# A four-layer graph network: message rows fetched a turn ahead, and twelve row places with paired one-hots in two reductions

### What does this kernel compute?

```python
# layer 0: mean of the edge rows by src, then three dense layers with batch norm
sums = segment_sum(edge_attr, src); cnt = segment_sum(ones, src)
v_e = sums / maximum(cnt, 1)
# layer 1: mean of x[src] by dst, then one dense layer
agg = segment_sum(x[src], dst) / maximum(degree, 1)
# layer 2: a message per edge type; mean by dst; dense, layer norm, gelu
msg_input = concatenate([x[src], x[dst]])
messages = (einsum(msg_input, Wmsg) + bmsg)[edge_type]
agg = segment_sum(messages, dst) / maximum(count, 1)
# layer 3: messages scaled by edge weight and degrees, summed by dst
out = segment_sum((x @ W)[row] * norm[:, None], col) + b
x = layernorm(x + layer(x))     # after each of the four
```

### What was edited?

Layer 2: GpSimd fetches the message rows of turn 0 before its first scatter, and those of turn i + 1 after its second and third scatter of turn i, into one of two buffers (the second lies over the lane lists, which are read no more). It scatters the fetched rows of turn i after its first scatter of turn i.

Target stages of layers 0 and 1: turns alternate between six even and six odd places (five of the odd ones in a free part of `big`), with semaphores of their own, so that a load may run twelve tiles ahead. ACT writes the target lanes of every tile to `dst_lane` (in layer 0 that is a second operation beside its copy, and it replaces an operation on GpSimd behind the stage). DVE makes the one-hots of two tiles at once from `dst_lane`, and waits for ACT (`kept`) instead of the load.

Source stages of layers 1 and 3: the source lanes are loaded tile by tile, and no longer three tiles at a time, and DVE waits for each.

```diff
+EVEN, ODD = (RR + 1) // 2, RR // 2
+
+
 def fills_before(stage, r):
-    return sum(RR for s in FILLS[:FILLS.index(stage)] if s[0] == "g" or r % LANE_SETS == 0)
+    return sum(EVEN if s in (("g", 0), ("g", 1)) else RR for s in FILLS[:FILLS.index(stage)] if s != ("s", 2) or r % LANE_SETS == 0)
...
-        fetched_rows = ring_raw[:, RING * BLK * ROW_G:(RING + 1) * BLK * ROW_G].rearrange("p (k w) -> p k w", k=BLK)
         assert (RING + 1) * BLK * ROW_G <= ARING * CB * ROW_A
+
+
+        def odd_rows(q, r):
+            n = BLK * (ROW_A if q == 0 else ROW_G)
+            if r == RING - 1:
+                return ring_raw[:, RING * n:(RING + 1) * n]
+            return B[:, 4 * COLS + r * n:4 * COLS + (r + 1) * n]
+        assert 4 * COLS + (RING - 1) * BLK * ROW_A <= GROUPS * D and (RING + 1) * BLK * ROW_A <= ARING * CB * ROW_A
+
+        assert TILES * BLK + 2 * RR * BLK <= 2 * COLS
+
+        def rows_of(q, r, odd=0):
+            return odd_rows(q, r) if odd else (slot_rows if q == 0 else node_rows)[:, r, :]
...
+        lane_lists = sb("lane_lists", [P, 2, TILES * BLK], BF16)
+        lanes, lanes_t = lane_lists[:, 0, :], lane_lists[:, 1, :]
+
+        fetched_rows = [v.rearrange("p (k w) -> p k w", k=BLK) for v in (
+            ring_raw[:, RING * BLK * ROW_G:(RING + 1) * BLK * ROW_G],
+            lane_lists[:, :, :].rearrange("p v n -> p (v n)").bitcast(F32)[:, 0:BLK * ROW_G])]
...
+        odd_in = edge_in[0:3] + [sem(f"odd_in{r}") for r in range(3, RING)]
+
+        def odd_before(q, r):
+            return (16 * ROUNDS if r < 3 else 0) + 16 * ODD * q
+
+
+        def wait_rows(eng, q, h, r, odd):
+            if odd:
+                eng.wait_ge(odd_in[r], h * 16 + (odd_before(q, r) + 16))
+            else:
+                eng.wait_ge(rows_in[r], h * 16 + (16 * fills_before(("g", q), r) + 16))
...
+            def load_turn(q, h, odd, free=True):
+                i = h * 2 + odd
+                at = loaded(at_blk, q, i, SP, MAXB)
+                for r in range(RING):
+                    if free:
+                        sp.wait_ge(products, i * RING + (q * TILES - RING + r + 1))
+                        sp.wait_ge(kept, i * RING + (q * TILES - RING + r + 1))
+                    sp.dma_start(rows_of(q, r, odd), (slots if q == 0 else gbuf)[bass.ds(at[r], P), :]).then_inc(
+                        (odd_in if odd else rows_in)[r], 16)
+
+            def load_wide(q):
+                for odd in range(2):
+                    load_turn(q, 0, odd, q > 0)
+                with sp.Fori(1, ODD) as h:
+                    for odd in range(2):
+                        load_turn(q, h, odd)
+                load_turn(q, ODD, 0)
...
             def load_lanes(layer, i):
                 wide = SPAN[layer]
-                for r in range(0, RING, LANE_SETS):
-                    n = min(LANE_SETS, wide - r)
+                step = LANE_SETS if layer == 2 else 1
+                for r in range(0, wide, step):
+                    n = min(step, wide - r)
                     if layer > 1 or not first_of(i):
                         sp.wait_ge(src_hots, i * wide + (GATHERED[layer] - wide + r + n))
                     sp.sem_inc(issued, 1)
-                    sp.dma_start(lane_bc[r // LANE_SETS][:, 0:n, :].rearrange("p r n -> p (r n)"),
+                    sp.dma_start(lane_bc[r // LANE_SETS][:, r % LANE_SETS:r % LANE_SETS + n, :].rearrange("p r n -> p (r n)"),
                                  lane_rows[int(layer == 2), bass.ds(i * (RING * BLK) + r * BLK, n * BLK), :].rearrange(
                                      "c n -> (c n)")[None, :].broadcast_to([P, n * BLK * P])).then_inc(rows_in[r], 16)
...
-            steps.link(pool.tensor_tensor(lane_f, key_s[:, :, :, P_SRC],
-                                          back[:, 0, :, None].broadcast_to([P, TILES, BLK]), ALU.add))
...
                     pool.indirect_dma_start(
-                        fetched_rows[:, k, 0:D], None, msg_rows,
+                        fetched_rows[i % 2][:, k, 0:D], None, msg_rows,
                         bass.IndirectOffsetOnAxis(fetch_list[:, i, k:k + 1], 0)).then_inc(fetched, 16)
 
                 def scatter_fetched(i):
@@ -698,25 +748,26 @@
                     pool.sem_inc(issued, 1)
                     pool.indirect_dma_start(
                         gbuf, bass.IndirectOffsetOnAxis(fetch_list[:, i, BLK:BLK + 1], 0),
-                        fetched_rows[:, :, :].rearrange("p k w -> p (k w)"), None,
+                        fetched_rows[i % 2].rearrange("p k w -> p (k w)"), None,
                         bounds_check=NBLK - 1, oob_is_err=False).then_inc(fetched_sent, 16)
 
                 if layer == 2:
                     pool.wait_ge(msgs_out, 16 * STEPS)
                     pool.sem_inc(issued, 1)
+                    for k in range(BLK):
+                        fetch_messages(0, k)
 
                     for i in range(RR):
                         for r in range(WIDE):
                             scatter_block(i, r)
-                            if r == 0 and i > 0:
-                                scatter_fetched(i - 1)
-                            if r == WIDE - 2 and i > 0:
+                            if r == 0:
+                                scatter_fetched(i)
+                            if r == 1 and 0 < i < RR - 1:
                                 pool.wait_ge(fetched_sent, 16 * i)
                                 pool.sem_inc(issued, 1)
-                            if r >= WIDE - 2:
+                            if r in (1, 2) and i < RR - 1:
                                 for k in range(2):
-                                    fetch_messages(i, 2 * (r - WIDE + 2) + k)
-                    scatter_fetched(RR - 1)
+                                    fetch_messages(i + 1, 2 * (r - 1) + k)
...
+            def keep_turn(q, h, odd):
+                i = h * 2 + odd
+                for r in range(RING):
+                    rows = rows_of(q, r, odd).rearrange("p (k w) -> p k w", k=BLK)
+                    wait_rows(act, q, h, r, odd)
+                    if q == 0:
+                        act.copy(pays[:, bass.ds(i * RING + r, 1), :].rearrange("p a (k w) -> p (a k) w", k=BLK),
+                                 rows[:, :, D:ROW_A])
+                    act.activation(dst_lane[:, bass.ds(i * (RING * BLK) + r * BLK, BLK)],
+                                   rows[:, :, D + P_SRC if q == 0 else AW],
+                                   ACT.Identity, bias=back[:, q, bass.ds(i * RING + r, 1)]).then_inc(kept, 1)
+
             def keep(q):
-                with act.Fori(0, RR) as i:
-                    for r in range(RING):
-                        act.wait_ge(rows_in[r], i * 16 + (16 * fills_before(("g", q), r) + 16))
-                        if q == 0:
-                            act.copy(pays[:, bass.ds(i * RING + r, 1), :].rearrange("p a (k w) -> p (a k) w", k=BLK),
-                                     slot_rows[:, r, :].rearrange("p (k w) -> p k w", k=BLK)[:, :, D:ROW_A]).then_inc(
-                                kept, 1)
-                        else:
-                            act.activation(dst_lane[:, bass.ds(i * (RING * BLK) + r * BLK, BLK)],
-                                           node_rows[:, r, :].rearrange("p (k w) -> p k w", k=BLK)[:, :, AW],
-                                           ACT.Identity, bias=back[:, 1, bass.ds(i * RING + r, 1)]).then_inc(kept, 1)
+                with act.Fori(0, ODD) as h:
+                    for odd in range(2):
+                        keep_turn(q, h, odd)
+                keep_turn(q, ODD, 0)
...
-                def one_round(i, beside=False):
+                def one_round(i, beside=False, h=None, odd=0):
                     for r in range(RING):
                         t = i * RING + r
-                        rows = (slot_rows if q == 0 else node_rows)[:, r, :].rearrange("p (k w) -> p k w", k=BLK)
+                        rows = rows_of(q, r, odd).rearrange("p (k w) -> p k w", k=BLK)
                         pe.wait_ge(hot_ready, t + (q * TILES + 1))
                         pe.wait_ge(added, t + (q * TILES + 1))
-                        pe.wait_ge(rows_in[r], i * 16 + (16 * fills_before(("g", q), r) + 16))
+                        wait_rows(pe, q, i if h is None else h, r, odd)
                         for j in range(BLK):
                             ins = pe.matmul(bank(r % 3, width), hots[:, r, j * P:(j + 1) * P], rows[:, j, 0:width],
                                             start=j == 0, stop=j == BLK - 1)
...
+                if q < 2:
+                    with pe.Fori(0, ODD) as h:
+                        for odd in range(2):
+                            one_round(h * 2 + odd, h=h, odd=odd)
+                    one_round(RR - 1, h=ODD)
+                    return
...
-                def one_hot(i, r):
-                    dve.wait_ge(products, i * RING + (q * TILES + r + 1))
-                    at = i * RING + r
```

(52 more changed lines are left out.)

### What does the profiler show before the change?

The page is one execution under the profiler, slowest core; times in us unless marked ns, Lnnn a source line. Parts: engine busy times, 40 slices in busy tenths (PEclk is TensorE's granted clock), DMA queues, the critical chain, the costliest instruction groups (busy, mean ns, idle before and its releaser), DMA issues.

```text
span 4039.8 us, 87622 instructions
## 1 busy us (share of the span) xinstructions
PE 2960.2 (73%) x22101; PEld 2580.3 (64%) x22102; DVE 2477.7 (61%) x6634; ACT 1087.2 (27%) x3283; POOL 1923.2 (48%) x1876
## 2 busy tenths in 40 slices
PE   7455444444368886776888799999879976877996
PEld 7232322222257756776887499999868866776885
DVE  6666666666667785333777644444447774334887
ACT  0111000000011144554222332222223037788003
POOL 3777777777710034775000067777744005774000
PEclk9999999999999998998999899999989988998998
DMA  5444444444467725776776244444457826776883
GB/s 189 147 142 141 145 147 142 142 144 148 130 193 235 235 68 187 268 272 202 242 234 182 105 158 158 160 161 160 133 167 223 250 74 222 264 275 202 266 265 119
DMA packets 431355, 736.72 MB, mean 182 GB/s; under 512 B 71749, under 2 KB 207566, under 8 KB 430270
## 3 DMA queue, kind: packets, MB, share of 16 engines
q1 hardware_dynamic: 336846, 498.35, 40.7%
q0 software_dynamic: 94448, 237.72, 16.2%
HBM read 486.89 MB, written 294.76 MB: 193 GB/s over the span
## 4 chain that ended last, share of the span: by engine, by line
POOL 28%; PE 20%; issue 19%; DMA 16%; DVE 8%; DVEq 3%; ACT 2%; SPq 2%; POOLq 1%; ACTq 0%
POOL slots L639 18%; PE ps L1205 11%; DMA gbuf<-ring_raw,to_blk 8%; POOL gbuf L687 6%; POOL ring_raw L692 3%; DMA ring_raw<-msg_rows,tables 3%; DMA ring_raw<-slots 2%; DMA ring_raw<-gbuf 2%; DVEq L424 2%; DVE hot_raw L1631 2%; PE ps L1084 2%; DVE hot_raw L1623 1%; PE ps L1242 1%; PE ps L1279 1%; SPq L424 1%
## 5 line engine op out<-in xcount | busy, mean ns | idle before, releaser
L1205 PE MATMUL ps<-ring_raw,hot_raw 128*128 128x128 f32 (+2 forms) x8256 | 1030.1, 282 | 191.8 <-DVE hot_raw L1623 128.8
L1205 PEld LDWEIGHTS ps<-ring_raw,hot_raw 128*128 128x128 f32 x8256 | 970.5, 193 | 262.6 <-DVE hot_raw L1623 95.0
L687 POOL DMA_INDIRECT gbuf<-ring_raw,to_blk x731 | 751.4, 1028 | 790.8 <-ACT ring_raw L841 431.3
L639 POOL DMA_INDIRECT slots<-ring_raw,idx_edges x782 | 763.6, 976 | 241.0 <-issue 241.0
L1231 PE MATMUL ps<-big,hot_raw 128*128 x5160 | 584.8, 276 | 21.7 <-ACT ring_raw L841 18.2
L1231 PEld LDWEIGHTS ps<-big,hot_raw 128*128 128x128 f32 x5160 | 579.0, 192 | 28.0 <-issue 27.7
L1119 PE MATMUL ps<-big 128*49 128x343 bf16 (+6 forms) x784 | 263.5, 489 | 405.2 <-DVE big L1519 403.9
L1119 PEld LDWEIGHTS ps<-big 128*49 128x49 bf16 x784 | 113.9, 159 | 547.8 <-DVE big L1519 313.6
L1641 DVE TENSOR_TENSOR big<-big,ps 128x128 f32 (+2 forms) x1032 | 295.3, 286 | 274.4 <-PE ps L1205 232.7
L841 ACT COPY ring_raw<-ps 128x512 f32<-128x512 f32 x473 | 277.9, 588 | 647.8 <-DMA gbuf<-ring_raw,to_blk 404.1
L1623 DVE SCALAR_TENSOR_TENSOR hot_raw<-ring_raw,back,lane_ids 128x512 f32<-128x512 f32 x516 | 386.0, 748 | 86.0 <-DMA ring_raw<-slots 43.1
(11 more groups left out here) (260 smaller groups left out, 3407.5 us busy)
## 6 DMA issues: line engine op xcount, KB each, us to landing
ring_raw<-gbuf SPq DMA_DIRECT2D x774, 268.0 KB, 3.2
ring_raw<-slots SPq DMA_DIRECT2D x258, 272.0 KB, 3.3
ring_raw<-in_edge_attr SPq DMA_DIRECT2D x111, 448.0 KB, 3.9
zr<-lane_rows SPq DMA_DIRECT2D x129, 384.0 KB
zt<-lane_rows SPq DMA_DIRECT2D x86, 384.0 KB
pays_raw<-key_rows SPq DMA_DIRECT2D x112, 224.0 KB
big<-src_rows SPq DMA_DIRECT2D x112, 112.0 KB
slots<-ring_raw,idx_edges POOLq DMA_INDIRECT x782
```

The source lines that it names most:

```text
L639: pool.indirect_dma_start(edges, bass.IndirectOffsetOnAxis(idx_edges[0:n, u, j:j + 1], 0), edge_rows[0:n, u, j, :], None).then_inc(scatter ...
L687: pool.indirect_dma_start(gbuf, bass.IndirectOffsetOnAxis(to_blk[:, t:t + 1], 0), node_rows[:, r, :], None, bounds_check=NBLK - 1, oob_is_ ...
L1205: ins = pe.matmul(bank(r % 3, width), hots[:, r, j * P:(j + 1) * P], rows[:, j, 0:width], start=j == 0, stop=j == BLK - 1)
```

### How fast was the old version?

| | before |
|---|---|
| time, median of 3 runs | 4040.55 us (4036.57 to 4042.65) |
| profiled execution, its own time | 4041.8 us |
| its span | 4039.8 us |
| PE busy | 2960.2 us (73%) |
| DVE busy | 2477.7 us (61%) |
| GpSimd (POOL) busy | 1923.2 us (48%) |
| ACT busy | 1087.2 us (27%) |
| DMA, mean over the span | 182 GB/s |
| granted PE clock, mean | 0.958 |

### Faster or slower?

Change in run time: -1.1%.

| | before | after |
|---|---|---|
| median, six runs each | 4041.6 us | 3996.11 us |
| ratio | | 0.9889 (0.9877 to 0.9902) |
| profiled execution, its own time | 4041.8 us | 3997.4 us |
| span | 4039.8 us | 3995.4 us |
| PE busy | 2960.2 us | 2975.1 us |

A forecast was written before the change was run, and what follows sets the result against it. In the target stages of layers 0 and 1 a chain of free place, load and one-hot was taken to bound, in layer 2 the late fetches; 31 + 28 + 42 + 4 = 105 us off 4040.6 gave 3935 us, range 3905 to 3980.

The forecast's parts named there:

- the pace of layer 3's target stage: Target stages of layers 0 and 1: twelve places bring 1.04 and 1.05 us a tile, saving about 31 and 28 us.
- had room: Target stages of layers 0 and 1: DVE, 40.6 of 50 us busy at layer 3's pace, could take the faster pace.
- The part on layer 2: Layer 2, source stage and its end: fetching rows a turn ahead starts PE's target stage at about 2915 us, 42 us earlier.
- GpSimd stays just under PE's turn: Layer 2, source stage: GpSimd's ten issues take about 13.3 us, PE's turn 13.6 us, if nothing waits in between.
- Loading source lanes tile by tile: Source stages of layers 1 and 3: smoother loading, but GpSimd is full there, so 4 us in all.
- The rival named: Target stages of layers 0 and 1: late one-hots and lagging GpSimd add 0.1 us a tile, 52 us, 4090 us; slower 0.03.

### Why was the prediction wrong?

The forecast was 3935 us (3905 to 3980), a gain of 105 us: 31 and 28 us in the target stages of layers 0 and 1, 42 us in layer 2, 4 us from the source lanes. The kernel took 3996.11 us and gained 45.5 us.

**The main cause.** The target stages of layers 0 and 1 were freed of their loads, and then paced by VectorE, whose sequence the same change had made longer. With the wait for the product (already covered by an earlier wait) and the increment of a semaphore that nobody waits for taken out in front of each pair of one-hots, and nothing else, the kernel took 3937.13 us, 2 us from the forecast. These two small instructions cost 59 us by the medians and 65 us by the ratios to the kernel before: 0.2 us in each of 129 pairs is 26 us a stage, and the stages measured 25.6 and 29.0 us shorter without them. That this run lands on the forecast is hardly luck: against the kernel before its two target stages are 33.6 and 25.5 us shorter (31 and 28 forecast), layer 2's source stage with the gap behind it 43 us (42), the source stages of layers 1 and 3 together 6 us (4).

**The step that failed** was to take the pace of layer 3's target stage, 1.03 us a tile, for layers 0 and 1, as 1.04 and 1.05 us, for 31 and 28 us, although VectorE's sequence there is longer. Measured were 1.13 and 1.17 us a tile in windows of the stages, and a gain of 8.0 us in layer 0 and a loss of 3.5 us in layer 1. The prediction read that VectorE was busy 40.6 of 50 us and "had room". It had none. The busy share leaves out what the queue does between operations. In layer 3 of the kernel before, VectorE's pairs of one-hots started 1.85 and 1.87 us apart within a turn, and 2.20 and 2.79 us in turn across its head, where six addresses are read into registers: 1.04 us a tile, the whole of that stage's pace. The diff put a second wait and an increment into each pair of layers 0 and 1, 0.2 us for two tiles, and 1.04 us became 1.13 us in layer 0. After the change VectorE was busy less (38.4 of 50 us) and set the pace. The Trainium skill, "Perfetto Trace Analysis", Identifying Dependency Chains, says that an instruction that waits for several engines may get instructions of their own in front of it for the further waits. The trace agrees: the second wait has an entry of its own in VectorE's queue, 0.04 us and a pause of 0.05 us.

**Pairing itself was taken for a gain.** Single one-hots with the same twelve places took 3926.33 us and stages of 266.2 and 272.2 us, no slower than the best paired form (267.2 and 274.9 us): within a turn one tile costs VectorE 0.86 us, so two 1.72 us, a pair at best 1.81 us. The kernel before already had the cheaper form; its trouble was the load, 32.2% of its chain in layer 0.

**The part on layer 2 was right, and to the size.** It was put at 42 us: the fetches of the last turn no longer stand between PE's last tile and the next stage, and GpSimd stays just under PE's turn. Measured were 15.2 us in the source stage and 27.7 us in the gap behind it, 42.9 us. That part alone on the kernel before gave a ratio of 0.9885, the whole change 0.9889. PE started the target stage at 2911 us where 2915 us was forecast (PE had begun 3 us earlier). That GpSimd would be full and no longer wait shows in the trace too: its 28.8 us of waiting for fetches in 500 us are gone.

**Loading source lanes tile by tile** was put at 4 us. Layer 1's source stage became 6.5 us shorter, layer 3's 1.5 us; this part was not run alone, but in all six builds that have it layer 1's source stage took 330.6 to 334.8 us, and in the two without it 337.0 and 338.0 us. The gap ahead of layer 1's source stage grew by 4.4 us and the one behind it by 3.8 us (by 1.2 to 5.3 and 0.5 to 3.8 us in the other builds with this part); why was not tried.

**The rival named** for a slower kernel, one-hots late behind ScalarE's two operations, did not happen: in 200 us of layer 1, VectorE waited 1.6 us for ScalarE's lanes. Its price, 0.1 us a tile, is by coincidence the size of what the two stages lost against the forecast; the place of it, in VectorE's own queue, was not seen.

**Left open.** Layer 3's target stage took 269.0 us before and 276.9 us after with the same code (268.9 us with layer 2's change alone, 268.6 us with single one-hots, 273.3 us with one wait and no increment, 277.4 and 277.3 us with one of the two instructions left out). That is up to 8 us of the 60 missing. It lies at the heads of the turns: the two steps across them take 2.20 and 2.79 us in the builds of about 269 us, 2.30 and 2.90 us in the one of 273.3 us, and 2.40 and 3.01 us in those of 277 us, with all other steps alike, and 0.2 us in each of 43 turns is 9 us. The instructions there are the same and the read takes as long (0.81 and 1.41 us in turn); the pauses around it are longer (0.23 us instead of 0.14 us at the loop's branch, 0.15 us instead of 0.05 us before the first sum). The same heads make layer 1 longer than layer 0 in the kernel after: 2.64 and 3.23 us against 2.38 and 2.97 us. What sets these pauses was not tried. Nor is it known why layer 2's target stage, with the same code, took 303.7 us before and 297.9 us after (303.0 us with layer 2's change alone).

### What carries over to other kernels?

When a wait is removed, the stage goes to the next pacer, so measure that one by its start-to-start time and not by its busy share: VectorE at 77% busy was full here. Before giving a loop the pace of another that looks like it, count the waits, register sums and increments that each puts between two operations, and what stands at the head of a turn, in time per tile. A wait that an earlier wait of the same engine already covers can be dropped, and here that alone made the two stages 33 us shorter.

### What did the runs show of the hardware that was not expected?

- On VectorE a further satisfied wait against a computed value cost 0.10 us, and a semaphore increment of its own cost another 0.10 us, each in full, when VectorE set the pace (sum to one-hots 0.42 us with both, 0.32 us with either, 0.21 us with neither). The Trainium skill, "VectorE: DVE Perf Modes", The DRAIN you can't avoid, reports that a semaphore on the completion of an operation costs nothing extra. No run here tests that: the increment that was taken out was an instruction of its own.
- In the single one-hots VectorE also had two waits before each, and they started 0.20 us after a sum that followed the last one-hot at once (1254.74 to 1254.94), but 0.31 us after a sum before which VectorE had stood idle (1253.76 to 1254.07). So the second wait does not cost 0.1 us everywhere. The two distances suggest that the queue does its entries while the engine is busy with what came before; that was not tried.
- At the head of every turn, where six addresses are read into registers, the read takes 0.81 and 1.41 us in turn, and VectorE then stands idle for about 0.3 and 0.9 us in layer 3 of the kernel before, and 0.52 and 1.12 us in that of the kernel after, with the same instructions.
